# A gated mixer and a soft mixture of experts: both phases in one block, and the mixer's half batches in another order

## The chip, the cores and the metric

One Trainium2 chip, all 8 cores; each core takes 2 of the 16 batch rows and runs the same program. The metric is the device time in microseconds (us) of the slowest core.

## The reference

```python
# x (16, 1024, 256); all float32
xn = layernorm(x)
z = sigmoid(xn @ Wz + bz);  hh = xn @ Wh + bh
h[t] = (1 - z[t]) * h[t-1] + z[t] * hh[t]                  # scan over the 1024 positions
x1 = x + layernorm(h)
n2 = layernorm(x1)
o  = q + mha(q=slot_query (16 slots), k=v=n2, d_W...)      # 16 heads of 16; the dispatch
y_e = (silu(ln_e(o_e) @ W1_e + b1_e) * silu(ln_e(o_e) @ Wg_e + bg_e)) @ W2_e + b2_e   # expert e on slot e, F = 1024
o  = o + y
out = x1 + layernorm(mha(q=n2, k=v=o, c_W...))             # the combine
```

## The kernel before, in words

The work of a core is written as two functions, each with a block of its own: `dispatch_phase` (L217) and `slot_phase` (L779). A block holds one instruction stream per engine; at its end all engines meet before the next block begins. Inside a stream the order is written out by hand, and the engines meet by semaphores.

**The mixer.** A core's 2 rows of 1024 positions are cut in 4 half batches u = 0 to 3 of 512 positions. For each, VectorE takes statistics of x (`stats_x`), GpSimd raises the variance to -0.5 and normalises into n (`norm_x`; VectorE for u = 0), TensorE transposes n (`transposed_x`), ScalarE and VectorE each copy one half out of PSUM (`keep_nT`), TensorE multiplies by Wz and Wh (`projection(u, e)`, e = 0, 1 for the two halves of the 256 features; four 512-column matmuls, which the trace shows as eight entries), ScalarE makes z and 1-z (`gates`), and VectorE forms z*hh and scans it (`recurrence(u, e)`). TensorE transposes h back (`tokens_of_h`), VectorE takes its statistics (`stats_h`), GpSimd makes scale and shift (`norm_h`: a pow, then a small multiply), ScalarE writes the normalised rows into the row buffer y (`normed_h`), and VectorE adds them to x (`residual`). ScalarE sums squares of x1 (`square_x1`; VectorE's `stats_x1` for u = 3), VectorE normalises into n2 (`norm_x1`), TensorE transposes it (`transposed_x1`), both copy (`keep_n2T`), and TensorE forms the dispatch scores against the folded key matrix mk (`scores`). Per batch row there follow a minimum (`smallest`), a shift (`guard`), exponentials, a normalising, transposes (`probabilities`), and the sums over positions (`weighted_sums`), whose result UT VectorE copies (`keep_u`).

PSUM has 8 banks; the tuples TN, PROJ, TH, T2, SC and UT_BANK say which of them each step of each half batch uses, and the extra waits in TensorE's order (`gated`, `kept_n`, `kept2`, y_ready) are for banks that must come free.

**The slots.** From UT, TensorE forms the attention values ao (L1266), VectorE adds a bias in four calls (L1023), TensorE multiplies by Wo (L1273), VectorE adds query and bias to get o (L1027), takes its statistics and normalises it into oln; TensorE transposes oln and o (L1280), VectorE copies the first into hT (L1044), and expert 0's first matmul can start (L1294). `busy(n)` puts n filler products on TensorE whose results nobody reads.

**The experts.** Each expert has three matrices of 1 MB (a page). 23 places hold pages 0 to 22; pages 23 to 47 refill places 0 to 8, each as soon as TensorE has used its old page. SyncE issues all loads in one order: x and the mixer's weights, pages 0 to 16, small packs and the stores of x1, then, as regions of the mixer come free, pages 17, 18, 19 (after the last `probabilities`), and 20 to 22 (after the last `weighted_sums`, L280); after that the refills. Between the experts 12 to 15 TensorE already forms scores of the combine, and after them the late scores, probabilities and outputs follow.

The functions that the diff touches:

## Time and profile before

| what | us |
|---|---|
| median of three timed runs | 255.72 (255.0 to 258.78) |
| the profiled execution, its own time | 253.17 |
| span of its slowest core (core 6) | 250.7 |
| spans of the eight cores | 247.5 to 250.7 |
| TensorE busy | 205.8 (82%) |
| VectorE busy | 135.1 (54%) |
| ScalarE busy | 71.7 (29%) |
| GpSimd busy | 42.3 (17%) |

The profile shows one execution, by its slowest core unless another is named. Times in its rows count from the first instruction of the core. A row of the timeline gives start, duration, engine, the line of the kernel, the operation, output<-inputs, and the idle time of the engine before it with what ended that. PE is TensorE's matmuls, PEld its weight loads, DVE VectorE, ACT ScalarE, POOL GpSimd, SP SyncE. The fourth number of a window's row is the TensorE clock that was granted, as a share of 2.4 GHz.

### The profile page before, as it was taken

To read this page: it belongs to the slowest core of one execution; us is meant where nothing else is said; L and a number is where in the kernel's file an instruction comes from. 1 tells how busy PE (TensorE), PEld (TensorE's weight loads), DVE (VectorE), ACT (ScalarE), POOL (GpSimd) and SP (SyncE) were. 2 spreads that over 40 slices of the span, in tenths; PEclk is the share of its full clock that TensorE was granted. 3 is DMA by queue.
4 is the path that set the end of the run, shared out by engine and by line. 5 is a ranking of instruction groups with operands and counts; after the bars stand their busy time and mean duration, and the time that the engine had idled before them with its cause. 6 is when DMAs were issued, how large, how long until landed. Compare 5 with 4: busy or idle time off the path is not lost.

```text
span 250.6 us, 4433 instructions; the slowest of 8 cores (247.5 to 250.7 us)
## 1 busy us (share of the span) xinstructions
PE 205.8 (82%) x1500; PEld 135.1 (54%) x1500; DVE 135.1 (54%) x332; ACT 71.7 (29%) x164; POOL 42.3 (17%) x81
## 2 busy tenths in 40 slices
PE   0099999985597999797999958769889799899991
PEld 0064564552353688564666625346666576248880
DVE  0588486797793832144555642111555465488443
ACT  0112439385605321201222201010110180225561
POOL 2158220314030000020000000002000002033642
PEclk9999999999569999999999986995999997786999
DMA  6999999999986504297999999999999960000134
GB/s 158 279 380 339 337 335 341 354 343 324 334 310 236 152 0 157 82 268 280 285 322 334 339 344 343 348 343 346 336 360 333 344 242 0 0 0 4 43 124 167
DMA packets 10149, 62.45 MB, mean 249 GB/s; under 512 B 1136, under 2 KB 1136, under 8 KB 3472
## 3 DMA queue, kind: packets, MB, share of 16 engines
q1 hardware_dynamic: 10128, 62.18, 73.4%
q8 instruction: 12, 0.20, 0.3%
q14 instruction: 9, 0.07, 0.1%
HBM read 57.98 MB, written 4.19 MB: 248 GB/s over the span
## 4 chain that ended last, share of the span: by engine, by line
PE 35%; DMA 8%; DVE 7%; issue 4%; ACT 3%; DVEq 1%; POOLq 0%; POOL 0%; SPq 0%; ACTq 0%
PE ps L1294 8%; DMA expert_page<-experts 8%; PE ps L1499 6%; PE ps L1309 4%; PE ps L1394 3%; PE ps L1375 3%; DVE sg L1056 2%; ACT sg L925 2%; PE ps L1484 2%; PE ps L1326 2%; DVE hg L1062 2%; PE ps L1257 1%; DVE hgT L1067 1%; PE ps L1468 1%; PE ps L1466 1%
## 5 line engine op out<-in xcount | busy, mean ns | idle before, releaser
L1294 PE MATMUL ps<-expert_page,hT 128*32 128x256 f32 x512 | 34.6, 412 | 5.9 <-DMA expert_page<-experts 5.4
L925 ACT ACTIVATE sg<-sg 128x512 f32<-128x512 f32 x16 | 10.1, 630 | 82.2 <-DVE sg L1056 82.2
L683 PE MATMUL ps<-nT,w 128*128 128x512 f32 x64 | 31.6, 645 | 0.3 <-DVE nT L488 0.3
L1294 PEld LDWEIGHTS ps<-expert_page,hT 128*32 128x32 f32 x512 | 19.3, 116 | 17.1 <-issue 10.8
L1056 DVE TENSOR_TENSOR sg<-ps,bias 128x512 f32<-128x512 f32 x16 | 11.0, 689 | 23.3 <-PE ps L1294 23.2
L1309 PE MATMUL ps<-expert_page,hgT 128*32 128x256 f32 x256 | 18.0, 398 | 6.5 <-DVE hgT L1067 6.5
L667 PE MATMUL ps<-ident,n 128*128 128x128 f32 x64 | 10.0, 311 | 16.1 <-DVE n L479 12.0
L683 PEld LDWEIGHTS ps<-nT,w 128*128 128x128 f32 x64 | 12.8, 208 | 14.5 <-issue 14.5
L706 PE MATMUL ps<-n2T,mk 128*128 128x512 f32 x32 | 17.1, 691 | 3.7 <-DVE n2T L543 2.0
L667 PEld LDWEIGHTS ps<-ident,n 128*128 128x128 f32 x64 | 8.6, 162 | 20.0 <-issue 20.0
L1257 PE MATMUL ps<-n2T,ident 128*128 128x256 f32 x60 | 15.1, 392 | 1.8 <-PEq L246 1.8
L1309 PEld LDWEIGHTS ps<-expert_page,hgT 128*32 128x32 f32 x256 | 8.3, 113 | 14.0 <-issue 11.9
L1499 PE MATMUL ps<-nv,pT 128*128 128x256 f32 x64 | 15.7, 396 | 0.0
L728 PE MATMUL ps<-p_early,n 128*128 128x256 f32 x64 | 14.3, 381 | 0.8 <-ACT p_early L414 0.8
L1062 DVE SCALAR_TENSOR_TENSOR hg<-sg,bias 128x256 f32<-128x256 f32 x16 | 7.8, 484 | 13.2 <-ACT sg L925 13.2
L1257 PEld LDWEIGHTS ps<-n2T,ident 128*128 128x128 f32 x60 | 10.8, 190 | 5.8 <-issue 4.6
L706 PEld LDWEIGHTS ps<-n2T,mk 128*128 128x128 f32 x32 | 6.8, 223 | 12.4 <-issue 12.4
L728 PEld LDWEIGHTS ps<-p_early,n 128*128 128x128 f32 x64 | 12.0, 190 | 2.8 <-issue 1.3
L1499 PEld LDWEIGHTS ps<-nv,pT 128*128 128x128 f32 x64 | 12.4, 202 | 1.6
L1394 PE MATMUL ps<-mA,n2T 128*128 128x192 f32 x64 | 11.7, 326 | 0.0
L460 DVE BATCH_NORM_STATS2 x_st<-xt 128x6 f32<-128x256 f32 x20 | 7.0, 413 | 8.0 <-DMA xt<-x 7.8
L1231 DVE SCALAR_TENSOR_TENSOR xt<-ps,oc_r,xt 128x256 f32<-128x256 f32 x16 | 7.0, 479 | 7.8 <-POOL oc_r L912 7.8
(171 smaller groups left out, 316.4 us busy)
## 6 DMA issues: line engine op xcount, KB each, us to landing
expert_page<-experts SPq DMA_DIRECT2D x48, 1024.0 KB, 21.5
xt<-x SPq DMA_DIRECT2D x4, 512.0 KB, 11.6
x_kept<-xt SPq DMA_DIRECT2D x4, 512.0 KB, 12.8
xt<-x_kept SPq DMA_DIRECT2D x2, 1024.0 KB, 24.4
out<-xt SPq DMA_DIRECT2D x8, 256.0 KB, 2.4
comb_w<-comb_w SPq DMA_DIRECT2D x1, 1155.0 KB, 17.8
w<-mix_w SPq DMA_DIRECT2D x1, 1044.0 KB, 9.9
slot_w<-slot_w SPq DMA_DIRECT2D x1, 786.0 KB, 33.0
```

The costliest lines, as they stand in the source:

```text
L667: last = tr(ps[:, bank + c, j * P:(j + 1) * P], src[:, j, c * P:(c + 1) * P], t.ident[:, :])
L683: last = mm(ps[:, PROJ[u][e] + k, :], w[:, c, e * P:(e + 1) * P], t.nT[:, u % 2, c], start=(c == 0), stop=(c == C - 1))
L706: last = mm(ps[:, SC[u] + m, :], t.mk[:, c, m * P:(m + 1) * P], t.n2T[:, u // 2, c, columns_of(u)], start=(c == 0), stop=(c == C - 1))
L728: last = mm(ps[:, UT_BANK[b], c * HQ:(c + 1) * HQ], t.n2[:, b, j, c * P:(c + 1) * P], p[:, h, j % HT], start=(j == 0 and c == 0), stop=(j ...
L925: a.activation(t.sg[:, q], t.sg[:, q], ACT.Silu).then_inc(sem.ug_silu, 1)
L1056: v.tensor_tensor(t.sg[:, q], ps[:, UG + q, :], t.bias[:, 0:2 * D], ALU.add).then_inc(sem.ug_biased, 1)
L1062: v.scalar_tensor_tensor(t.hg[:, q], t.sg[:, q, 0:D], own[:, e:e + 1], t.sg[:, q, D:2 * D], ALU.mult, ALU.mult).then_inc(sem.hgt_made, 1)
L1257: mm(ps[:, SPARE, 0:D], t.ident[:, :], t.n2T[:, 0, 0, 0:D], start=True, stop=True, skip_group_check=True)
L1294: last = mm(ps[ROWS * j:ROWS * (j + 1), UG + q, n * D:(n + 1) * D], t.hT[:, c, e * ROWS:(e + 1) * ROWS], w[:, c, j * D:(j + 1) * D], start ...
L1309: last = mm(ps[ROWS * j:ROWS * (j + 1), YE, 0:D], t.hgT[:, q, n * 32:(n + 1) * 32], w2[page_of(m)][:, n], start=(e == 0 and n < 4), stop=( ...
L1394: last = mm(ps[:, bank, j * width:(j + 1) * width], t.n2T[:, b, c, (first + j) * P:(first + j + 1) * P], t.mA[:, b, c], start=False, stop= ...
L1499: last = mm(out_tile(i, j), pT[:, i % BUFS, (j * C + c) * P:(j * C + c + 1) * P], nv[:, b, c], start=(c == 0), stop=(c == C - 1), skip_gro ...
```

## The change

What it does, in the order of the time line:

- Both phases are put in one block; the streams of `slot_phase` follow those of `dispatch_phase` without a meeting of the engines. The wait on `zeroed` becomes one on `consts_built`.
- TensorE starts with 16 filler products. Both projections of half batch 0 stand ahead of the transposes of half batch 1, and the key matrix mk is formed right behind those. The following projections, transposes and scores stand in another order with other banks. Six filler products (PAUSE) stand behind `scores(1)`.
- VectorE copies nT of half 0 ahead of the statistics of half 1; the two scans of halves 2 and 3 have other work between them; `residual(1)` stands ahead of the last scan; `stats_h(3)` behind `norm_x1(1)`; `smallest` and `guard` stand elsewhere.
- A second row buffer y1: `normed_h(u)` waits for the residual of u - 2 instead of u - 1.
- The sums UT of a row lie in two banks, one per half of the features, and ScalarE and VectorE each copy one. Silu's table is loaded between the two copies. Page 20 is loaded after the first row's sums.
- In the slots' chain the four bias calls become one; query plus bias are added by TensorE with the identity, ahead of its wait for ao; VectorE takes statistics straight from PSUM, and ScalarE copies o beside it; o is transposed ahead of oln, and other numbers of filler products stand between.

The diff, with the change of indentation left out:

```diff
 AHEAD = 3
+AO_BANK, O_BANK = 1, 5
+WARM, PAUSE = 16, 6
...
     x1_kept = nc.dram_tensor("x1_kept", [B, P, T * D], F32, kind="Internal").ap()
-    dispatch_phase(nc, sem, ps, keep, pages, x, mix_w, slot_w, slot_rows, expert_bias, experts, x1_kept)
-    slot_phase(nc, sem, ps, keep, pages, comb_w, experts, x1_kept, out)
+    with nc.Block() as block:
+        dispatch_phase(nc, block, sem, ps, keep, pages, x, mix_w, slot_w, slot_rows, expert_bias, experts, x1_kept)
+        slot_phase(nc, block, sem, ps, keep, pages, comb_w, experts, x1_kept, out)
 def sbuf_plan(nc):
...
 tensor("y", [P, HT, D], F32, at["rows"])
+tensor("y1", [P, HT, D], F32, at["p_early"] + half)
 tensor("rows", [TOK, 4, D], F32, at["rows"])
...
 sp.dma_start(pages[page_of(m)][:, :], experts[e][:, n * PAGE:(n + 1) * PAGE]).then_inc(arrived(sem, m), 16)
-def dispatch_phase(nc, sem, ps, keep, pages, x, mix_w, slot_w, slot_rows, expert_bias, experts, x1_kept):
+def dispatch_phase(nc, block, sem, ps, keep, pages, x, mix_w, slot_w, slot_rows, expert_bias, experts, x1_kept):
 t = keep
...
 X = t.xt
-TN, PROJ, TH, T2 = (0, 2, 2, 6), ((6, 0), (6, 0), (0, 4), (0, 4)), (2, 6, 6, 4), (2, 2, 2, 6)
-SC = (0, 4, 2, 6)
-UT_BANK = (0, 4)
+TN, PROJ, TH, T2 = (0, 2, 4, 6), ((6, 0), (6, 0), (4, 0), (4, 0)), (2, 6, 6, 4), (2, 2, 2, 4)
+SC = (0, 6, 2, 4)
+UT_BANK, SPARE = (0, 6), 3
+Y = (t.y, t.y1)
 def half(u):
...
     return slice(u % 2 * HS, (u % 2 + 1) * HS)
-with nc.Block() as block:
 @block.sync
...
     load_matrix(sp, sem, pages, 19, experts)
+    sp.wait_ge(sem.u_done, 1)
+    load_matrix(sp, sem, pages, 20, experts)
     sp.wait_ge(sem.u_done, B)
-    for m in range(20, PAGES):
+    for m in range(21, PAGES):
         load_matrix(sp, sem, pages, m, experts)
...
     g.memset(t.mhalf[:, :], -0.5)
-    g.memset(t.zero[:, :], 0.0).then_inc(sem.zeroed, 1)
+    g.memset(t.zero[:, :], 0.0)
     pool.wait_ge(sem.ident_built, 2)
...
     norm_h(1)
+    scale_x1(1)
     norm_h(2)
-    scale_x1(1)
     norm_h(3)
...
         act.wait_ge(sem.h_norm, u + 1)
-        if u:
-            act.wait_ge(sem.x1_ready, u)
+        if u >= 2:
+            act.wait_ge(sem.x1_ready, u - 1)
         for j in range(HT):
-            last = a.activation(t.y[:, j], ps[:, TH[u] + j // 2, (j % 2) * D:(j % 2 + 1) * D], ACT.Identity,
+            last = a.activation(Y[u % 2][:, j], ps[:, TH[u] + j // 2, (j % 2) * D:(j % 2 + 1) * D], ACT.Identity,
                                 scale=t.h_r[:, u, 0, j:j + 1], bias=t.h_r[:, u, 1, j:j + 1])
...
                      ACT.Copy).then_inc(sem.p_kept0, 1)
+    def keep_u(b):
+        act.wait_ge(sem.u_done, b + 1)
+        a.activation(t.UT[:, 0, :, b], ps[:, UT_BANK[b], 0:HQ], ACT.Copy).then_inc(sem.ut_act, 1)
     act.wait_ge(sem.w_loaded, 16)
...
     keep_nT(0)
-    gates(0, [0])
+    gates(0)
     keep_nT(1)
-    gates(0, [1])
-    keep_nT(2)
-    gates(1)
-    keep_nT(3)
     act.wait_ge(sem.mk_done, 1)
     a.activation(t.mk[:, :, :], ps[:, 4, :].rearrange("p (c q) -> p c q", c=C), ACT.Copy).then_inc(sem.mk_kept, 1)
+    gates(1, [0])
+    keep_nT(2)
+    gates(1, [1])
+    keep_nT(3)
     normed_h(0)
...
     gates(2, [1])
-    gates(3)
+    gates(3, [0])
     normed_h(1)
-    a.activation(t.warm[:, :], t.zero[:, :], ACT.Exp)
+    gates(3, [1])
     keep_n2T(0)
     square_x1(1)
+    a.activation(t.warm[:, :], t.zero[:, :], ACT.Exp)
     normed_h(2)
+    keep_n2T(1)
     normed_h(3)
-    keep_n2T(1)
     square_x1(2)
     keep_n2T(2)
+    keep_n2T(3)
     exponentials(0)
-    keep_n2T(3)
     keep_p(0)
...
     keep_p(1)
+    keep_u(0)
+    a.activation(t.warm2[:, :], t.zero[:, :], ACT.Silu)
+    keep_u(1)
 @block.vector
...
         dve.wait_ge(sem.y_ready, u + 1)
-        v.tensor_tensor(X[:, u // 2, half(u)], X[:, u // 2, half(u)], t.y[:, :], ALU.add).then_inc(sem.x1_ready, 1)
+        v.tensor_tensor(X[:, u // 2, half(u)], X[:, u // 2, half(u)], Y[u % 2][:, :], ALU.add).then_inc(sem.x1_ready, 1)
     def norm_x1(u):
...
         dve.wait_ge(sem.u_done, b + 1)
-        v.tensor_copy(t.UT[:, :, :, b], ps[:, UT_BANK[b], :].rearrange("p (c q) -> p c q", c=C))
+        v.tensor_copy(t.UT[:, 1, :, b], ps[:, UT_BANK[b] + 1, 0:HQ]).then_inc(sem.ut_dve, 1)
     stats_x(0)
     norm_x(0)
+    keep_nT(0)
     stats_x(1)
-    keep_nT(0)
-    stats_x(2)
     dve.wait_ge(sem.qT_done, 1)
...
     last.then_inc(sem.qb_built, 1)
-    stats_x(3)
+    stats_x(2)
     recurrence(0, [0])
     keep_nT(1)
+    stats_x(3)
     recurrence(0, [1])
+    dve.wait_ge(sem.mk_done, 1)
+    v.tensor_copy(t.c[:, :], ps[:, 5, 2 * NQ:2 * NQ + 2]).then_inc(sem.c_kept, 1)
     keep_nT(2)
...
     keep_nT(3)
-    dve.wait_ge(sem.mk_done, 1)
-    v.tensor_copy(t.c[:, :], ps[:, 5, 2 * NQ:2 * NQ + 2]).then_inc(sem.c_kept, 1)
     residual(0)
-    recurrence(2)
+    recurrence(2, [0])
     stats_h(1)
+    recurrence(2, [1])
+    norm_x1(0)
     recurrence(3, [0])
-    norm_x1(0)
+    residual(1)
     recurrence(3, [1])
-    residual(1)
     keep_n2T(0)
     stats_h(2)
+    norm_x1(1)
     stats_h(3)
-    norm_x1(1)
+    keep_n2T(1)
     residual(2)
-    keep_n2T(1)
+    smallest(0)
     residual(3)
     stats_x1(3)
-    smallest(0)
     norm_x1(2)
     norm_x1(3)
+    keep_n2T(2)
     smallest(1)
+    keep_n2T(3)
     guard(0)
-    keep_n2T(2)
-    keep_n2T(3)
     smallest(2)
...
     keep_p(0)
-    dve.wait_ge(sem.zeroed, 1)
+    dve.wait_ge(sem.consts_built, 1)
     v.tensor_copy(t.selrow[:, :], t.zero[:, 0:1].to_broadcast([P, P])).then_inc(sem.sel_built, 1)
...
     keep_u(0)
+    dve.wait_ge(sem.ut_dve, 1)
+    v.memset(ps[:, AO_BANK, 0:H // 4 * TOK], 0.0).then_inc(sem.ao_zeroed, 1)
+    dve.wait_ge(sem.slot_loaded, 48)
+    v.tensor_tensor(t.sq_bo[:, :], t.rows[:, 0], t.rows[:, 1], ALU.add).then_inc(sem.sq_made, 1)
     keep_u(1)
...
             for c in range(C):
-                last = mm(ps[:, UT_BANK[b], c * HQ:(c + 1) * HQ], t.n2[:, b, j, c * P:(c + 1) * P],
-                          p[:, h, j % HT], start=(j == 0 and c == 0), stop=(j == T - 1), skip_group_check=True)
+                last = mm(ps[:, UT_BANK[b] + c, 0:HQ], t.n2[:, b, j, c * P:(c + 1) * P],
+                          p[:, h, j % HT], start=(j == 0), stop=(j == T - 1), skip_group_check=True)
         last.then_inc((sem.u_half, sem.u_done)[h], 1)
+    def busy(n):
+        for _ in range(n):
+            mm(ps[:, SPARE, 0:P], t.ident[:, :], t.ident[:, :], start=True, stop=True, skip_group_check=True)
     pe.wait_ge(sem.ident_built, 4)
+    busy(WARM)
     transposed_x(0)
...
     projection(0, 0)
+    projection(0, 1)
     transposed_x(1)
-    projection(0, 1)
-    transposed_x(2, *kept_n(2))
-    projection(1, 0, *gated(1))
-    tokens_of_h(0, *kept_n(3))
-    projection(1, 1, *gated(2))
-    transposed_x(3, *gated(3))
     pe.wait_ge(sem.qb_built, 1)
...
     last.then_inc(sem.mk_done, 1)
-    projection(2, 0, *gated(4))
-    projection(2, 1, (sem.mk_kept, 1), (sem.c_kept, 1))
+    projection(1, 0, *gated(1))
+    transposed_x(2, (sem.mk_kept, 1), (sem.c_kept, 1))
+    tokens_of_h(0, *kept_n(2))
+    projection(1, 1, *gated(2))
+    transposed_x(3, *gated(3))
+    projection(2, 0)
+    projection(2, 1, *gated(4))
     tokens_of_h(1, *kept_n(4))
...
     tokens_of_h(2, (sem.y_ready, 2))
-    tokens_of_h(3, *gated(8))
-    scores(0, *gated(7))
+    tokens_of_h(3, *gated(7))
+    scores(0, *gated(8))
     transposed_x1(1, *kept2(1))
-    scores(1, (sem.y_ready, 4))
+    scores(1, (sem.y_ready, 3))
+    busy(PAUSE)
     transposed_x1(2, *kept2(2))
-    transposed_x1(3, (sem.y_ready, 3))
+    transposed_x1(3, (sem.y_ready, 4))
     scores(2, *kept2(3))
...
     weighted_sums(1, 1)
-def slot_phase(nc, sem, ps, t, pages, comb_w, experts, x1_kept, out):
+def slot_phase(nc, block, sem, ps, t, pages, comb_w, experts, x1_kept, out):
 UG, YE, RES, SPARE = 0, 2, 7, 3
...
 c_wk, c_wv, c_wqT, c_wo = [comb[n].rearrange("p (c n) -> p c n", c=C) for n in ("wk", "wv", "wqT", "wo")]
-slot_query, d_bo, ln_g, ln_b = [t.rows[:, n] for n in range(4)]
+ln_g, ln_b = t.rows[:, 2], t.rows[:, 3]
 w1, wg = [[page[:, :].rearrange("p (c f) -> p c f", c=C) for page in pages] for _ in range(2)]
...
     return ps[:, bank, j * D:(j + 1) * D]
-with nc.Block() as block:
 @block.sync
...
     a = nc.scalar
-    a.activation(t.warm2[:, :], t.zero[:, :], ACT.Silu)
     def silu(e):
...
         last.then_inc(sem.oc_squared, 1)
+    act.wait_ge(sem.o_step, 1)
+    a.activation(t.o[:, :], ps[0:TOK, O_BANK, 0:D], ACT.Copy).then_inc(sem.o_kept, 1)
     for e in range(E):
...
     v = nc.vector
-    v.memset(ps[:, GA, 0:NG * TOK], 0.0).then_inc(sem.ao_zeroed, 1)
-    dve.wait_ge(sem.slot_loaded, 48)
-    v.tensor_tensor(t.sq_bo[:, :], slot_query, d_bo, ALU.add).then_inc(sem.sq_made, 1)
     dve.wait_ge(sem.ao_done, 1)
-    for g in range(NG):
-        last = v.tensor_scalar(t.ao[:, g], ps[:, GA, g * TOK:(g + 1) * TOK], slot["bvp"][:, g:g + 1], None, ALU.add)
-    last.then_inc(sem.ao_kept, 1)
+    v.tensor_tensor(t.ao[:, :, :], ps[:, AO_BANK, 0:NG * TOK].rearrange("p (g t) -> p g t", g=NG),
+                    slot["bvp"].unsqueeze(2).to_broadcast([P, NG, TOK]), ALU.add).then_inc(sem.ao_kept, 1)
     dve.wait_ge(sem.o_done, 1)
-    dve.wait_ge(sem.sq_made, 1)
-    v.tensor_tensor(t.o[:, :], ps[0:TOK, GA + 1, 0:D], t.sq_bo[:, :], ALU.add).then_inc(sem.o_step, 1)
+    v.bn_stats(t.o_st[:, :], ps[0:TOK, O_BANK, 0:D]).then_inc(sem.o_step, 1)
     dve.wait_ge(sem.o_step, 1)
-    v.bn_stats(t.o_st[:, :], t.o[:, :]).then_inc(sem.o_step, 1)
+    v.bn_aggr(t.o_mv[:, :], t.o_st[:, :]).then_inc(sem.o_step, 1)
     dve.wait_ge(sem.o_step, 2)
-    v.bn_aggr(t.o_mv[:, :], t.o_st[:, :]).then_inc(sem.o_step, 1)
-    dve.wait_ge(sem.o_step, 3)
     v.tensor_scalar(t.o_v[:, 0:1], t.o_mv[:, 1:2], EPS, None, ALU.add)
...
     dve.wait_ge(sem.o_var, 1)
+    dve.wait_ge(sem.o_kept, 1)
     v.scalar_tensor_tensor(t.oln[:, :], t.o[:, :], t.o_v[:, 1:2], ln_g, ALU.add, ALU.mult).then_inc(sem.o_step, 1)
-    dve.wait_ge(sem.o_step, 4)
+    dve.wait_ge(sem.o_step, 3)
     dve.wait_ge(sem.o_pow, 1)
...
     dve.wait_ge(sem.ot_done, 1)
-    dve.wait_ge(sem.ht_zeroed, 1)
-    v.tensor_copy(t.hT[:, :, :].rearrange("p c (e n) -> p c e n", n=STEP)[:, :, :, 0:B],
-                  ps[:, GA + 2, 0:C * TOK].rearrange("p (c e b) -> p c e b", c=C, b=B)).then_inc(sem.ht_kept, 1)
-    dve.wait_ge(sem.ot_done, 2)
     for c in range(C):
...
     last.then_inc(sem.ot_kept, 1)
+    dve.wait_ge(sem.ot_done, 2)
+    dve.wait_ge(sem.ht_zeroed, 1)
+    v.tensor_copy(t.hT[:, :, :].rearrange("p c (e n) -> p c e n", n=STEP)[:, :, :, 0:B],
+                  ps[:, GA + 2, 0:C * TOK].rearrange("p (c e b) -> p c e b", c=C, b=B)).then_inc(sem.ht_kept, 1)
     def add_bias(e):
...
         last.then_inc(sem.pick_made, 1)
-        dve.wait_ge(sem.zeroed, 1)
+        dve.wait_ge(sem.consts_built, 1)
         v.tensor_copy(t.crowA[:, :, :], t.zero[:, 0:1].unsqueeze(2).to_broadcast([P, B, H * NA])) \
...
             mm(ps[:, SPARE, 0:D], t.ident[:, :], t.n2T[:, 0, 0, 0:D], start=True, stop=True, skip_group_check=True)
-    busy(2)
     pe.wait_ge(sem.slot_loaded, 48)
     pe.wait_ge(sem.ao_zeroed, 1)
+    pe.wait_ge(sem.ut_act, B)
+    pe.wait_ge(sem.ut_dve, B)
     for g in range(NG):
...
                 h = GH * g + j
-                last = mm(ps[32 * j:32 * j + DH, GA, g * TOK:(g + 1) * TOK], wv[:, c, h * DH:(h + 1) * DH],
+                last = mm(ps[32 * j:32 * j + DH, AO_BANK, g * TOK:(g + 1) * TOK], wv[:, c, h * DH:(h + 1) * DH],
                           t.UT[:, c, h * NQ:(h + 1) * NQ, :].rearrange("p q b -> p (q b)"),
...
     last.then_inc(sem.ao_done, 1)
-    busy(2)
+    pe.wait_ge(sem.sq_made, 1)
+    mm(ps[0:TOK, O_BANK, 0:D], t.ident[0:TOK, 0:TOK], t.sq_bo[:, :], start=True, stop=False, skip_group_check=True)
     pe.wait_ge(sem.ao_kept, 1)
     for g in range(NG):
-        last = mm(ps[0:TOK, GA + 1, 0:D], t.ao[:, g], wop[:, g], start=(g == 0), stop=(g == NG - 1))
+        last = mm(ps[0:TOK, O_BANK, 0:D], t.ao[:, g], wop[:, g], start=False, stop=(g == NG - 1), skip_group_check=True)
     last.then_inc(sem.o_done, 1)
-    busy(7)
-    for n, src in enumerate((t.oln, t.o)):
-        pe.wait_ge((sem.o_ln, sem.o_step)[n], 1)
-        for c in range(C):
-            last = tr(ps[:, GA + 2 + n, c * TOK:(c + 1) * TOK], src[:, c * P:(c + 1) * P], t.ident[0:TOK, 0:TOK])
-        last.then_inc(sem.ot_done, 1)
+    busy(1)
+    pe.wait_ge(sem.o_kept, 1)
+    for c in range(C):
+        last = tr(ps[:, GA + 3, c * TOK:(c + 1) * TOK], t.o[:, c * P:(c + 1) * P], t.ident[0:TOK, 0:TOK])
+    last.then_inc(sem.ot_done, 1)
+    busy(4)
+    pe.wait_ge(sem.o_ln, 1)
+    for c in range(C):
+        last = tr(ps[:, GA + 2, c * TOK:(c + 1) * TOK], t.oln[:, c * P:(c + 1) * P], t.ident[0:TOK, 0:TOK])
+    last.then_inc(sem.ot_done, 1)
     pe.wait_ge(sem.ht_kept, 1)
```

## Rows read from the trace of the kernel before

**Rows 1.** The cores: span, mean granted TensorE clock.
```profile
core 6: 250.7 us, clock 0.924
```

**Rows 2.** The chain of waits, core 6: start, duration (us), what.
```profile
141.01 20.19 DMA expert_page<-experts
```

**Rows 3.** Timeline, core 6, 102 to 117 us: start, duration, engine, line, what, [idle before].
```profile
102.71 0.69 DVE L578 COPY UT<-ps 128x512 f32<-128x512 f32 x1 [5.70 <-PE ps L728]
...
105.44 0.73 PE L1266 MATMUL ps<-UT,slot_w 128*16 128x32 f32 x64
...
106.30 0.73 DVE L1023 TENSOR_SCALAR ao<-ps,slot_w 128x32 f32<-128x32 f32 x4 [1.35 <-PE ps L1266]
...
109.25 0.41 DVE L1027 TENSOR_TENSOR o<-ps,sq_bo 32x256 f32<-32x256 f32 x1 [2.23 <-PE ps L1273]
...
109.77 0.42 DVE L1030 BATCH_NORM_STATS2 o_st<-o 32x6 f32<-32x256 f32 x1
...
113.47 3.66 PE L1294 MATMUL ps<-expert_page,hT 128*32 128x256 f32 x64 [0.50 <-DVE hT L1044]
```

**Rows 4.** SyncE's waits, core 6: total, times, longest (us).
```profile
SPq L280 <- PE ps L728: 7.2, 1, 7.2
```

**Rows 5.** Timeline, core 6, 12 to 55 us.
```profile
12.24 1.73 PE L738 MATMUL ps<-w 128*128 128x16 f32 x8
...
12.69 1.41 DVE L460 BATCH_NORM_STATS2 x_st<-xt 128x6 f32<-128x256 f32 x4 [2.33 <-DMA xt<-x]
...
14.84 0.68 DVE L488 COPY nT<-ps 128x512 f32<-128x512 f32 x1
...
15.66 6.47 PE L683 MATMUL ps<-nT,w 128*128 128x512 f32 x8 [1.69 <-DVE nT L488]
...
22.84 3.60 PE L683 MATMUL ps<-nT,w 128*128 128x512 f32 x8
...
53.11 1.28 DVE L507 TENSOR_TENSOR_SCAN h<-a,h 128x512 f32<-128x512 f32 x1 [0.24 <-DVE h L500]
```

**Rows 6.** Timeline, core 1, TensorE, from 15 us.
```profile
15.79 6.62 PE L683 MATMUL ps<-nT,w 128*128 128x512 f32 x8 [0.29 <-DVE nT L488]
```

**Rows 7.** Timeline, core 6, 56 to 77 us, VectorE and ScalarE.
```profile
56.02 1.41 DVE L460 BATCH_NORM_STATS2 x_st<-ps 128x6 f32<-128x256 f32 x4
...
64.49 1.93 ACT L376 ACTIVATE y<-ps,h_r 128x256 f32<-128x256 f32 x4 [2.31 <-DVE xt L521]
...
66.53 1.23 DVE L521 TENSOR_TENSOR xt<-xt,y 128x1024 f32<-128x1024 f32 x1 [0.17 <-ACT y L376]
...
67.92 1.40 DVE L460 BATCH_NORM_STATS2 x_st<-xt 128x6 f32<-128x256 f32 x4 [0.17 <-DVE xt L521]
...
70.06 1.22 DVE L548 TENSOR_REDUCE mn<-ps 128x2 f32<-128x1024 f32 x1
...
71.20 2.66 DVE L528 TENSOR_SCALAR n<-xt,x_v,x_r 128x256 f32<-128x256 f32 x8
...
75.73 1.29 DVE L543 COPY n2T<-ps 128x512 f32<-128x512 f32 x2
```

**Rows 8.** Core 6: TensorE in the timeline, and windows (busy, clock, DMA share, GB/s).
```profile
63.62 1.94 PE L667 MATMUL ps<-ident,n 128*128 128x128 f32 x8 [3.48 <-DVE n L528]
...
67.26 6.27 PE L706 MATMUL ps<-n2T,mk 128*128 128x512 f32 x8 [1.70 <-ACT n2T L396]
...
76.78 7.11 PE L706 MATMUL ps<-n2T,mk 128*128 128x512 f32 x16 [1.50 <-DVE n2T L543]
...
63.50:67.00 3.50, 1.94 (x8) 0.50 1.01 320
67.00:73.00 6.00, 5.74 (x8) 0.54 1.00 374
```

**Rows 9.** Timeline, core 6, GpSimd, 49 to 60 us.
```profile
49.91 1.02 POOL L321 TENSOR_TENSOR h_r<-h_v,h_r 128x4 f32<-128x4 f32 x1
...
59.90 0.20 POOL L321 TENSOR_TENSOR h_r<-h_v,h_r 128x4 f32<-128x4 f32 x1
```

1800 lines of the change are left out of this document (900 added, 900 removed).

## The prediction

> **What bounds the kernel now.** First the view of the cores: the slowest core is 6 [rows 1], seven others lie within 3.2 us below it, so anything that helps one core only may not show. The profiled execution took 253.17 us, of which the slowest span is 250.7 us and 2.5 us lie around it; the three timed runs have a median of 255.72 us, so I add 2.55 us to a sum made against the profile. Then the chain of waits of the slowest core: from the first expert to 161 us it hangs on the stream of expert pages (one page lands 20.19 us after its issue, because that many pages are in front of it [rows 2]), and the stream can only begin once the first expert has used a page, since 23 pages fill the memory and all later ones refill a used one. After 161 us the chain is compute again, and the change touches nothing there. So the question is one: **when does the first expert's matmul start** (113.47 us [rows 3]), and is the DMA queue empty by then. Whatever moves that moment moves pages, experts and end alike.
>
> **Slot chain and boundary.** From the last copy of UT to the first expert matmul there are 10.8 us [rows 3]. The two blocks end and begin between 102.7 and 105.4: the copy ends at 103.4, and the first product matmul starts at 105.44 after two filler products. In one block the copy is split over two engines, each with half of its 0.69 us, and the matmuls follow about 0.2 us later: 102.71 + 0.35 + 0.2 = 103.25 instead of 105.44, 2.2 us less. Four bias calls of together 0.73 us become one; it costs at least one of them (0.18) and at most all (0.73); I take 0.25, being one call with the four calls' columns: 0.5 less (0 to 0.55). The add of o (109.25) is done by TensorE ahead of its wait, and the statistics start where the add did: 109.77 - 109.25 = 0.5 less. The copy of o by ScalarE (0.4) starts when the statistics end and must be done 1 us later, when aggregate and variance are, so it is hidden; without that cover it would cost 0.4. The four filler products and the transpose of o stand ahead of the transpose of oln on TensorE and, at about 0.24 us per filler entry of this stretch's L1257, end some 0.2 us too late: 0.2 more. Silu's table load goes under the second weighted sum, where ScalarE idles. Sum: **3.0 us less** (2.2 to 3.4).
>
> **Page 20 early.** Pages 20 to 22 now wait for the last weighted sum [rows 4]. Page 20 goes out 7 us sooner, into an idle queue. It gives nothing by itself, but without it the shorter chain would be overtaken: three pages of 1 MB need about 9 us from their issue, and the first expert's first product ends 8.6 us after the last sum; two need about 6. I cost it at nothing and let it keep the chain's gain whole.
>
> **Mixer, first part.** On core 6 the copy of nT waits behind the statistics of x's second piece: it starts at 14.84 though its transposes were done 2.3 us before, and projection 0 starts at 15.66 instead of 13.97, where the qT products end [rows 5]. The new order removes that: 1.7 us earlier. On core 1 the same projection starts at 15.79, only 0.3 us after its qT products [rows 6]: nothing to win. And both projections of the half batch now stand ahead of the second transposes, which ended when the next projection started (22.84) and will end at 23.7 (core 6) to 26.4 (core 1, if its clock rises no sooner), because the eight entries of a projection take 6.47 us at 1.2 GHz and 3.60 us at 2.4 [rows 5]. These transposes start VectorE's long chain, which took 31.5 us to the end of the last scan (53.11 + 1.28) in the old order. In the new one it is a copy, statistics, a recurrence, a copy, a recurrence, statistics, a recurrence, a copy, a wait for the row of half 0, a residual, and then, without a gap, three recurrences with statistics, norm and residual between them: seven recurrences at 2.2, three statistics at 2.2, three copies at 0.65, two residuals at 1.2, a norm at 1.4, and waits of 3.2, 31.0 us. The recurrence therefore ends between 0.8 us earlier and 2.9 later. With the residual of half 1 moved ahead of the last scan (1.2 us less behind it), the third statistics start 0.5 us sooner to 1.7 later; I take **0.3 later** as the slowest core is what counts. The 16 filler products at the start end near 6 us, and TensorE then idles till 10.5 or later; I give them nothing.
>
> **Mixer, second part.** From those statistics (56.02 in the old order) to the third scores (76.78) it takes 20.8 us now [rows 7]. In it VectorE waits: half 3's normalising waits for the residual of half 2, since there is one row buffer (ScalarE starts at 64.49, released by xt), and the last statistics and norms follow the residual at 66.53. With two buffers and the new order the chain is VectorE's work alone: three sets of statistics at 2.14 (67.92 to 70.06), three norms at 1.33 (half of 2.66), a copy at 0.65, two residuals at 1.23 and one minimum at 1.22, 14.7 us, plus 1.0 of remaining waits (for the row of half 3), plus 0.9 for the last copy and its latency: 16.6 us. **4.2 us less.** The minimum and the guard that stood ahead of the copies now follow them, so the exponentials come later against the scores: 7.5 us from scores to probabilities for 7.0, 0.5 more.
>
> **The clock.** TensorE becomes idle where it was not: about 3.0 us ahead of the third half's transposes of h (the scans are late, the projections are not), and about 2.9 us ahead of the transposes of x1's half 2, after the six PAUSE products. In the trace a gap of 3.48 us was followed by the lower clock (granted 0.50, that is 1.2 GHz; the scores' eight entries took 6.27 us), and one of 1.50 us was not (sixteen entries in 7.11) [rows 8]. The new gaps are nearer to 3.48. A fall at the first costs about 1 us on the path (up to 2.5), as the scores of half 0 hide some; one at the second costs about 2.2 (up to 4.3), as transposes and third scores stand on it. Bounds: 0 and 6.8. The slowest of eight cores will likely meet one: I take **2.0**.
>
> **GpSimd.** Its small multiply takes 0.20 us alone and 1.02 beside a scan of VectorE [rows 9]. I counted 1.0 for halves 0 and 1 and 0.2 for 2 and 3. The Trainium skill (SBUF — State Buffer, Who interferes with whom) says that a VectorE instruction with two SBUF inputs blocks a GpSimd one that reads SBUF, whichever comes first holding the port; the trace agrees. By that rule half 3's multiply, next to the residual of half 2, would wait too and the sum be 0.6 us worse; the row with the scan is the only one I have, and the sum goes without.
>
> **Sum.** -3.0 (chain) + 0.3 - 4.2 + 0.5 + 2.0 (mixer) = -4.4 us: 253.17 - 4.4 = 248.8 in a profiled execution, 251.3 as a median.
>
> **Rivals.** (A) *The clock holds*: no core falls in the new gaps, or only where it is hidden. Then -3.0 - 3.4 = -6.4 to -7.2: 249.0. For it: the gap is under 3.48 and the PAUSE products shorten it. (B) *The mixer's order nets nothing*: cores like core 1 lose 1.7 at the start and 2 to 3 to the clock; only the chain's gain is left, less something: 253.5. (C) *Slower*: the lower clock stays for 10 us after each of the two gaps, as the windows show for 63.5 to 72.5. It then costs 2.5 + 4.3 = 6.8 us, and with the start's 1.7 the change is -3.0 + 1.7 - 4.2 + 0.5 + 6.8 = +1.8: 257.5. It decides once low clock on the path costs more than 5 us with a late start, 6.4 with an early one. Against it: the work behind the gaps is closer together than it was. (D) *All better*: filler raises the clock before the first projection, so that 3 us of half speed vanish there as well: 246.5. Against: idle between 6 and 10.5 us.
>
> **Chances.** Forecast 0.45 (249.7 to 253), A 0.27, B 0.13, C 0.07, D 0.08. A median of this kernel tells 2% from no change; 2% below is 250.6 us, 2% above 260.8. Under 250.6 lie A, D and a quarter of the forecast's case: 0.46; above 260.8 only a C that also loses in the late stages: 0.03. The range leaves out most of D and of C: 247.3 to 255.0.
>
> **What would show it.** Right: the first expert matmul 7.6 to 8 us after the last weighted sum (10.9 now); pages 21 and 22 landed by then; no wait of ScalarE's normalising for xt; 16 to 17 us from third statistics to third scores; clock 0.50 in some cores near 54 to 60 and 69 to 75 us. The prediction is wrong if TensorE idles elsewhere (the copy of c behind the second recurrence holds the transposes of half 2, 0.9 us in my schedule), if the DMA queue is not empty at the first expert, or if the experts' stretch after 161 us changes length.

## The result, and the profile after

| kernel | median, us | executions |
|---|---|---|
| before | 255.83 (255.0 to 258.78) | 4 |
| changed | 252.45 (251.88 to 252.63) | 4 |

The ratio is 0.988, with an interval of [0.984, 0.993]: 3.4 us less, 1.2 us above the forecast of 251.3. Timed again later, beside other runs of before, the changed kernel took 252.27 us (249.88 to 259.38, 7 executions) beside 256.94, a ratio of 0.973 [0.969, 0.976]. The two intervals don't meet, so the gain is 1.2% by one timing and 2.7% by the other, 0.7% to 3.1% over both intervals, and not known closer than that. (Some executions run slow on one half of the chip; the ratios leave these out, the medians don't.)

The page and the view of the cores, of the changed kernel; the rows of before are [rows 1]:

```profile
core 0: 241.2 us, clock 0.945
...
core 3: 251.1 us, clock 0.902
...
die 0 (median of its cores): 245.2 us, clock 0.921
die 1 (median of its cores): 245.5 us, clock 0.930
```

The slowest core is no longer one of eight equals. Before, the spans lay within 3.2 us; now within 9.9, and the slowest alone sets the time. Seven cores stand at 246.8 or below. This execution is at the far end: over all executions that the ratios count, the spans of before lie within 2.5 to 7.1 us (mostly 3 to 5), those of the changed kernel within 4.9 to 9.9.

**The slots' chain**, core 3, start and duration in us, then engine and line, to be laid beside [rows 3]:

```profile
102.69 0.40 ACT L427 ACTIVATE UT<-ps 128x256 f32<-128x256 f32 x1 [5.58 <-PE ps L748]
102.70 0.42 DVE L593 COPY UT<-ps 128x256 f32<-128x256 f32 x1 [5.33 <-PE ps L748]
...
103.33 0.72 PE L1284 MATMUL ps<-UT,slot_w 128*16 128x32 f32 x64 [0.74 <-DVE UT L593]
...
104.18 0.29 DVE L1042 TENSOR_TENSOR ao<-ps,slot_w 128x128 f32<-128x128 f32 x1 [1.06 <-PE ps L1284]
...
106.61 0.42 DVE L1045 BATCH_NORM_STATS2 o_st<-ps 32x6 f32<-32x256 f32 x1 [2.14 <-PE ps L1292]
107.11 1.28 ACT L1008 ACT_TABLE_LOAD   x1 [4.02 <-DVE o_st L1045]
...
108.40 0.37 ACT L1008 ACTIVATE o<-ps 32x256 f32<-32x256 f32 x1
108.88 0.47 DVE L1054 SCALAR_TENSOR_TENSOR oln<-o,o_v,rows 32x256 f32<-32x256 f32 x1 [1.27 <-ACT o L1008]
...
109.13 1.99 PE L1274 MATMUL ps<-n2T,ident 128*128 128x256 f32 x8
109.88 0.47 DVE L1057 SCALAR_TENSOR_TENSOR oln<-oln,o_r,rows 32x256 f32<-32x256 f32 x1 [0.53 <-DVE oln L1054]
...
111.06 0.31 PE L1302 MATMUL ps<-ident,oln 32*128 32x32 f32 x2
...
112.01 1.29 PE L1316 MATMUL ps<-expert_page,hT 128*32 128x256 f32 x20 [0.65 <-DVE hT L1066]
```

The two copies of UT, the product 0.6 us behind them, one bias call of 0.29 us and the statistics straight from PSUM are all there. Then a row that the forecast didn't have: ScalarE loads a table (1.28 us) between the statistics and the copy of o, and VectorE idles 1.27 us for it. From the last weighted sum (102.2) to the first expert it is 9.8 us on every core of this execution; it was 11.2 or 11.3 on seven cores of before (12.8 on core 4, where the clock fell to 0.50 at 104.3). (Both count from the last start of a sum, 0.4 us ahead of the point from which the forecast has 10.9 now and 7.6 to 8 after; by this count it forecast 8.0 to 8.4.) That is 1.4 to 1.5 us less, for 3.0.

**The mixer's second part**, core 3, to be laid beside [rows 7]:

```profile
58.96 1.41 DVE L475 BATCH_NORM_STATS2 x_st<-ps 128x6 f32<-128x256 f32 x4
...
65.64 1.23 DVE L536 TENSOR_TENSOR xt<-xt,y 128x1024 f32<-128x1024 f32 x1
66.35 0.57 POOL L327 TENSOR_TENSOR h_r<-h_v,h_r 128x4 f32<-128x4 f32 x1
...
67.07 1.93 ACT L382 ACTIVATE y<-ps,h_r 128x256 f32<-128x256 f32 x4 [1.05 <-POOL h_r L327]
...
71.66 1.50 PE L755 MATMUL ps<-ident 128*128 128x128 f32 x12
...
74.45 1.06 PE L687 MATMUL ps<-ident,n 128*128 128x128 f32 x8 [1.29 <-DVE n L543]
...
76.84 7.03 PE L726 MATMUL ps<-n2T,mk 128*128 128x512 f32 x16
```

From the third statistics to the third scores it takes 17.9 us, for 20.8 before and 16.6 forecast. Half 3's normalising (67.07) waits for GpSimd, no longer for xt. Core 3 is one of the better here: over the eight cores the stretch takes 17.6 to 19.4 us, where before it took 20.8 on every one.

**Where the time went.** The comparison with the first profile of before misleads, as a second profile of the same kernel shows. Windows of core 6 in the first and in the second profile of before; after the stretch and its length come the busy times of TensorE, its weight loads, VectorE, ScalarE and GpSimd, then the granted clock:

```profile
30.00:37.00 7.00, 7.00 (x38) 4.59 (x36) 5.44 (x14) 2.37 (x4) 1.43 (x2) 1.00 0.98 335
...
52.00:60.00 8.00, 6.73 (x32) 4.01 (x32) 7.22 (x19) 5.51 (x15) 1.10 (x2) 1.00 1.00 346
60.00:68.00 8.00, 2.81 (x10) 2.07 (x10) 5.28 (x15) 5.44 (x14) 2.48 (x5) 0.64 0.99 323
```

```profile
30.00:37.00 7.00, 7.00 (x23) 3.55 (x22) 4.09 (x13) 2.16 (x4) 0.81 (x1) 0.81 1.00 342
...
52.00:60.00 8.00, 7.44 (x32) 4.38 (x31) 6.62 (x10) 5.13 (x10) 0.64 (x2) 0.81 1.02 337
60.00:68.00 8.00, 4.04 (x12) 1.57 (x10) 6.30 (x26) 3.94 (x12) 3.62 (x6) 1.00 0.97 327
```

There is a third level of the granted clock, 0.81, and all four cores of a die have it at about the same times. It stands in 13 of the 14 profiles taken of this kernel's versions, for 9 to 45 us of the span, and in the first profile of before nowhere. So the forecast was made on a luckily quick mixer; the 2.55 us that it added between profile and median make up for that in its total, not in its terms. Medians over the eight cores, read from the first and last start of each line:

| profile | last weighted sum starts | first expert starts | span, median of cores | span, slowest |
|---|---|---|---|---|
| before, first | 101.7 | 113.3 | 249.5 | 250.7 |
| before, again | 106.2 | 117.6 | 253.1 | 253.9 |
| changed, first | 100.2 | 110.0 | 245.2 | 251.1 |
| changed, again | 101.7 | 111.8 | 247.9 | 249.5 |

Like beside like (the two "again", same chip), the weighted sums end 4.5 us sooner and the first expert starts 5.8 us sooner. Of that the median core keeps 5.1 and the slowest 4.4. The forecast's sum was 4.4 too, out of other terms, as the same time cut in stretches shows (means of the eight cores, us):

| stretch | before, first | before, again | changed, first | changed, again | forecast |
|---|---|---|---|---|---|
| start to the third statistics of h | 55.5 | 59.7 | 55.7 | 57.2 | +0.3 |
| from there to the third scores | 20.8 | 20.8 | 18.3 | 18.4 | -4.2, and most of the clock's +2.0 |
| from there to the last weighted sum | 25.4 | 25.7 | 25.7 | 26.0 | +0.5 |
| from there to the first expert | 11.4 | 11.3 | 9.8 | 10.0 | -3.0 |

The missing 0.81 sits in the first row: by the first profiles it gained nothing, by the second 2.5 us.

### The profile page after: what moved, and what is told of

The parts are those of the page before. It is cut to its first block, busy times and chain, and to the rows that moved or that the text cites. A ratio compares the mean times of both kernels' runs of the same rounds, so it can differ in the third digit from the quotient of the medians.

```text
span 251.1 us, 4494 instructions; the slowest of 8 cores (241.2 to 251.1 us)
## 1 busy us (share of the span) xinstructions
PE 214.6 (85%) x1534; PEld 143.1 (57%) x1534; DVE 133.2 (53%) x328; ACT 74.3 (30%) x168; POOL 43.3 (17%) x81
## 4 chain that ended last, share of the span: by engine, by line
PE 65%; DVE 11%; DMA 10%; issue 5%; ACT 4%; POOL 2%; DVEq 1%; POOLq 0%; SPq 0%; ACTq 0%
PE ps L703 13%; PE ps L1316 9%; DMA expert_page<-experts 7%; PE ps L1521 6%; PE ps L748 6%; PE ps L1331 4%; PE ps L1274 3%; PE ps L1416 3%; PE ps L687 3%; PE ps L726 3%; PE ps L1397 2%; DMA xt<-x 2%; DVE x_st L475 2%; PE ps L1506 2%; PE ps L1348 2%
## 5 line engine op out<-in xcount | busy, mean ns | idle before, releaser
L1316 PE MATMUL ps<-expert_page,hT 128*32 128x256 f32 x512 | 35.3, 404 | 6.2 <-DMA expert_page<-experts 5.5
L703 PE MATMUL ps<-nT,w 128*128 128x512 f32 x64 | 33.8, 686 | 0.0
L703 PEld LDWEIGHTS ps<-nT,w 128*128 128x128 f32 x64 | 13.6, 220 | 15.7 <-issue 15.7
L726 PE MATMUL ps<-n2T,mk 128*128 128x512 f32 x32 | 15.9, 649 | 2.2 <-ACT n2T L402 2.2
L1274 PE MATMUL ps<-n2T,ident 128*128 128x256 f32 x48 | 14.3, 445 | 0.0
L1274 PEld LDWEIGHTS ps<-n2T,ident 128*128 128x128 f32 x48 | 9.9, 219 | 3.9 <-issue 2.5
## 6 DMA issues: line engine op xcount, KB each, us to landing
expert_page<-experts SPq DMA_DIRECT2D x48, 1024.0 KB, 20.8
xt<-x SPq DMA_DIRECT2D x4, 512.0 KB, 10.5
```

The lines of the kernel that those rows point to most:

```text
L703: last = mm(ps[:, PROJ[u][e] + k, :], w[:, c, e * P:(e + 1) * P], t.nT[:, u % 2, c], start=(c == 0), stop=(c == C - 1))
L726: last = mm(ps[:, SC[u] + m, :], t.mk[:, c, m * P:(m + 1) * P], t.n2T[:, u // 2, c, columns_of(u)], start=(c == 0), stop=(c == C - 1))
L1274: mm(ps[:, SPARE, 0:D], t.ident[:, :], t.n2T[:, 0, 0, 0:D], start=True, stop=True, skip_group_check=True)
L1316: last = mm(ps[ROWS * j:ROWS * (j + 1), UG + q, n * D:(n + 1) * D], t.hT[:, c, e * ROWS:(e + 1) * ROWS], w[:, c, j * D:(j + 1) * D], start ...
```

## The experiments

All were timed beside the kernel before on the same chip; its medians were 256.57, 256.94 and 257.45 us in the three groups (e1 to e4; the changed kernel again with e5 to e7; e8 to e10).

**One part at a time.** e1 is the changed kernel with the old mixer: order, banks, one row buffer, no WARM or PAUSE. e2 is the kernel before with the new mixer and its own two blocks and slots' chain.

```diff
-            busy(WARM)
...
-            projection(0, 1)
             transposed_x(1)
+            projection(0, 1)
...
-            busy(PAUSE)
```

> Only the slots' part of the change: one block, the UT sums in two banks and copied by two engines, Silu's table early, page 20 early, the shorter chain; the mixer in its old order, with one row buffer and no filler. Forecast's theory (chain 3.0 us, mixer 1.4 us): 252.8 us against 255.8 before, first expert matmul 7.7 us after the last weighted sum instead of 10.9. Rival (the mixer's order nets nothing or loses on the slowest core, the chain carries all): as the changed kernel or better, 251.8 to 252.6 us. If the chain's gain is swallowed by the page stream: 254 us or more.

> Only the mixer's part: new order, banks, second row buffer and fillers; two blocks, the old slots' chain, pages 20 to 22 together. Forecast's theory: 254.4 us. Rival (nothing on the slowest core): 255.5 to 256.5 us, with the eight spans spread over 6 us or more, because cores whose x lands late run both first projections at the lower clock ahead of the second transposes; the cores with the early x end 5 us or more below the same cores of before.

| kernel | median, us | ratio to before | last weighted sum | from it to the first expert |
|---|---|---|---|---|
| e1, chain alone | 255.78 (255.15 to 258.54) | 0.996 [0.994, 0.998] | 106.0 | 9.8 to 10.9 |
| e2, mixer alone | 251.72 (250.43 to 253.41) | 0.981 [0.977, 0.985] | 101.4 | 11.2 to 11.3 |

The mixer's order carries nearly all of it: the last sums start 4.6 us sooner than in e1 and 4.8 sooner than in the second profile of before, where the forecast had 3.4 for the work and 1.4 with the clock. Neither time came out as expected: e1's is 3 us above 252.8, e2's 2.7 below 254.4. The two ratios multiply to 0.977, near the 0.973 of the changed kernel's later timing, so by that one the halves add up; the 0.988 of its first timing stays unexplained. The chain brings 1.4 us on the four cores of e1 where the clock stays up, 0.3 to 1.1 on the others, and 0.8 us in the median of the times. On cores 0 and 1 the clock falls just there. TensorE of e1's core 0, and its windows:

```profile
111.66 2.87 PE L1271 MATMUL ps<-n2T,ident 128*128 128x256 f32 x8
...
115.54 1.93 PE L1313 MATMUL ps<-expert_page,hT 128*32 128x256 f32 x16 [0.66 <-DVE hT L1063]
```

```profile
113.00:116.00 3.00, 2.34 (x14) 1.25 (x16) 0.30 (x2) 0.00 (x0) 0.00 (x0) 0.50 0.03 3
```

The eight filler entries take 2.87 us for 1.99, and the first expert runs at 1.2 GHz. TensorE had been idle 1.79 us shortly ahead of them, for the late copy of o; the same 1.79 us stand in the changed kernel's core 3, where no fall followed, so that wait alone doesn't decide it. The expectation had 254 us or more for a chain whose gain is swallowed by the page stream. The time is there, but the rows speak against that cause: the DMA share is 0.03 when the first expert starts.

**The table load.** e5 puts the call that loads Silu's table behind the join of the two streams, at the head of the slots' one, instead of between the two copies of UT. e10 does the same and takes two of four filler products away ahead of the transposes of oln.

```diff
-            a.activation(t.warm2[:, :], t.zero[:, :], ACT.Silu)
             keep_u(1)
...
+        a.activation(t.warm2[:, :], t.zero[:, :], ACT.Silu)
         act.wait_ge(sem.o_step, 1)
         a.activation(t.o[:, :], ps[0:TOK, O_BANK, 0:D], ACT.Copy).then_inc(sem.o_kept, 1)
...
-        busy(4)
+        busy(2)
```

> The changed kernel with the small Silu call moved from between ScalarE's two copies of UT to the head of ScalarE's stream in the slots' part. In the changed kernel's trace a table load of 1.28 us stands between the statistics and ScalarE's copy of o, although a Silu table had been loaded 11 us earlier; the copy of o, the normalised rows, the transposes and expert 0 wait for it. Theory 1 (the load belongs to the first activation behind the join of the two streams, so an activation there takes it off the chain): load at about 0.1 us after the second copy of UT, from last weighted sum to first expert 1.2 to 1.6 us less than the 9.8 of the changed kernel, and 1 to 1.5 us off the time. Theory 2 (the load is brought on by the Copy behind the Silu): a load stays ahead of the copy of o, no difference.

> The changed kernel with Silu's table loaded at the head of the slots' stream of ScalarE (as in e5_table, 249.4) and with two filler products for four between the transposes of o and of oln. Theory: in e5_table the filler ended 0.5 us after oln was ready; with two it ends ahead of it, and the first expert starts 0.5 us sooner, 8.0 us after the last weighted sum for 8.5: 248.9. Rival: the filler held the clock; without two of it cores fall to 0.50 ahead of the first expert and the kernel takes 0.5 to 1 us longer than e5_table: 250 to 250.5.

ScalarE of e5, core 6, and the end of the chain of e10, core 0:

```profile
103.73 1.28 ACT L1006 ACT_TABLE_LOAD   x1
...
107.75 0.37 ACT L1008 ACTIVATE o<-ps 32x256 f32<-32x256 f32 x1 [2.53 <-DVE o_st L1045]
```

```profile
107.83 1.13 PE L1274 MATMUL ps<-n2T,ident 128*128 128x256 f32 x4
108.76 0.47 DVE L1057 SCALAR_TENSOR_TENSOR oln<-oln,o_r,rows 32x256 f32<-32x256 f32 x1 [0.53 <-POOL o_r L902]
...
109.38 0.28 PE L1302 MATMUL ps<-ident,oln 32*128 32x32 f32 x2 [0.42 <-DVE oln L1057]
...
110.31 2.53 PE L1316 MATMUL ps<-expert_page,hT 128*32 128x256 f32 x41 [0.66 <-DVE hT L1066]
```

The load now lies under TensorE's work, and the Copy behind the Silu call brings no load with it: theory 1 holds and theory 2 doesn't. From the last weighted sum to the first expert it is 8.5 to 8.9 us in e5 (8.5 on six cores) and 8.1 to 8.3 in e10, for 9.8. In e10 TensorE waits for oln and no longer oln for TensorE. Times: e5 249.44 us (249.25 to 251.25), ratio 0.971 [0.969, 0.974]; e10 250.0 (247.3 to 252.23), ratio 0.969 [0.962, 0.975]. Against the changed kernel's 0.973 [0.969, 0.976] neither is told apart by its ratio; the chain is, on all eight cores. By median and ratio they are the fastest two versions, which isn't shown against the changed kernel.

**The filler at the start.** e3 leaves the 16 products (WARM) out, e6 puts 24 in.

> The changed kernel without the 16 filler products at the start. Forecast's theory (the filler gives nothing, TensorE idles until x): 252.4 us as with it. Rival 1 (it raises the clock in cores whose x lands early, and these keep it): their first projections take 6 us and not 3.5 each, the fastest spans grow from 241 to 244 or more, the slowest stays near 252: same median. Rival 2 (the filler helps to bring on the granted clock of 0.81 that stands in the changed kernel's rows from 23 to 58 us): no row at 0.81, the slowest core 1 to 3 us sooner, 250 to 251 us.

> The changed kernel with 24 filler products at the start for 16. With 16 TensorE is at the higher clock from about 8 us, idles from 9.0 until x is normalised (11 to 12.4 us), and in seven of eight cores falls to 0.50 between 10 and 14 us. Theory 1 (the filler is worth what the first projections save at the higher clock, and 16 are too few): no core at 0.50 before 20 us, last scan 2 us earlier on most cores, 1.5 to 2.5 us off the time. Theory 2 (with all cores at the higher clock at once the granted clock goes to 0.81 sooner and for longer): gain under 0.5 us, or none. Theory 3 (the filler delays the first transposes): up to 1 us slower.

TensorE's first rows, of the changed kernel's core 0, of its core 3, and of e3's core 3:

```profile
10.97 1.06 PE L687 MATMUL ps<-ident,n 128*128 128x128 f32 x8 [1.88 <-DVE n L494]
...
12.98 7.10 PE L703 MATMUL ps<-nT,w 128*128 128x512 f32 x16 [0.15 <-DVE nT L503]
```

```profile
12.38 1.94 PE L687 MATMUL ps<-ident,n 128*128 128x128 f32 x8 [3.35 <-DVE n L494]
...
15.67 8.80 PE L703 MATMUL ps<-nT,w 128*128 128x512 f32 x16
```

```profile
10.76 1.94 PE L687 MATMUL ps<-ident,n 128*128 128x128 f32 x8 [10.76 <-DVE n L494]
...
14.06 9.82 PE L703 MATMUL ps<-nT,w 128*128 128x512 f32 x16
```

The filler does raise the clock. Core 0, whose x came early, idled 1.88 us behind it and kept full speed: transposes in 1.06 us, two projections in 7.10. Core 3 idled 3.35 us and fell back, but rose again sooner than the core without filler: 8.80 for 9.82. Over all cores but core 0 the two projections take 8.5 to 9.8 us in the two profiles with the filler and 8.8 to 10.0 in e3, so this gain is small and the ranges overlap. e3 took 253.75 us (251.61 to 254.94), ratio 0.987 [0.984, 0.991], with its last weighted sums at 103.4. The clock of 0.81 stands in it all the same, for 20 to 45 us of each core: rival 2 falls. With 24 products six of eight cores keep the clock through the first projections, and the last weighted sums start at 99.5; yet e6 took 251.5 (250.24 to 253.47), ratio 0.979 [0.974, 0.983], no better than 16. So the filler is worth about 2 us (e3 beside e4 below, which differs from the changed kernel in page 20 alone and ran in the same group: 253.75 for 251.6 us, last sums at 103.4 for 101.6), and more of it shows no gain in the time.

**Page 20, and one transpose's place.** e4 sends page 20 out with 21 and 22 again. e7 puts the transposes of half batch 1 back between the projections of half batch 0, and ScalarE's copy between the gates.

> The changed kernel with page 20 loaded behind the last weighted sum, with 21 and 22, as before. Forecast's theory: three pages take 9 us from their issue and the first product of the first expert ends 8.6 us after the sum, so refills start up to 0.5 us later and the time is 252.5 to 253. Rival (the stream is bound by the refills' release alone): 252.4, no difference. Rival (the stream of pages after it is one megabyte longer): 3 us slower, 255.4.

> The changed kernel with the transposes of half 1 between the two projections of half 0, as before (and ScalarE's copy of them between the gates). Theory 1 (on cores whose x lands late both projections run at the lower clock ahead of these transposes, which start VectorE's chain): last scan 1 to 2 us earlier on the latest cores, 1 to 2 us off the time, spans closer together. Theory 2 (the transposes then wait for GpSimd's n, TensorE idles where it did not, the clock falls): same or up to 1 us slower.

e4: 251.6 us (250.71 to 252.1), ratio 0.981 [0.978, 0.983]. The changed kernel wasn't timed in the same group; e4's ratio lies between its 0.973 and 0.988, so no loss shows and a small one can't be ruled out. Windows of e4's core 3 and of the changed kernel's, the DMA share being the second number from the end:

```profile
112.00:114.00 2.00, 1.48 (x28) 1.13 (x32) 0.23 (x1) 0.00 (x0) 0.00 (x0) 1.00 0.97 360
114.00:116.00 2.00, 2.00 (x43) 1.26 (x32) 0.69 (x1) 0.63 (x1) 0.00 (x0) 1.00 0.76 291
```

```profile
112.00:114.00 2.00, 1.99 (x39) 1.47 (x43) 0.00 (x0) 0.00 (x0) 0.00 (x0) 1.00 0.00 0
114.00:116.00 2.00, 1.68 (x32) 0.90 (x24) 1.09 (x2) 0.63 (x1) 0.00 (x0) 1.00 0.28 66
```

Page 20 early only makes the queue empty sooner: with it the queue idles for about 4 us from 111 on, without it hardly at all. The first refill is asked for 1.2 us after the first expert's start in both. First that request on core 3 of the changed kernel, then on core 3 of e4. The last row is e4's page 22, issued there at 104.03; its last number is the us from issue to landing:

```profile
113.18 0.33 SPq L218 DMA_DIRECT2D expert_page<-experts  x1
```

```profile
113.69 0.33 SPq L218 DMA_DIRECT2D expert_page<-experts  x1
...
expert_page<-experts SPq DMA_DIRECT2D x1, 1024.0 KB, 13.2
```

So in e4 page 22 lands at 117.2, 3.6 us behind that request. It is late on seven of e4's eight cores, by up to 4.2 us, and early on all eight cores of both profiles of the changed kernel, by 0.3 to 3.5 us. The first refill itself lands 7.3 us after the first expert's start in e4, for 6.6 and 7.1 (medians). The stream is overtaken, as the forecast feared, and the time doesn't show it.

e7: 251.7, ratio 0.979 [0.975, 0.983], with the last weighted sums at 101.1 for 101.7. The last scan ends 1.1 us earlier in the mean of its profile, as theory 1 has it, but the time isn't shorter.

**The second row buffer and PAUSE.** e8 goes back to one row buffer, e9 leaves the six products behind `scores(1)` out.

```diff
-    Y = (t.y, t.y1)
+    Y = (t.y, t.y)
...
-            if u >= 2:
-                act.wait_ge(sem.x1_ready, u - 1)
+            if u:
+                act.wait_ge(sem.x1_ready, u)
```

> The changed kernel with one row buffer: normed_h(u) waits for the residual of u - 1 again, all else as changed. Theory: in the new order half 3's normalising is released by GpSimd's small multiply, which ends 0.2 us after the residual of half 2 in the changed kernel's profile, so the second buffer is worth 0 to 0.4 us: 252 to 252.7 beside 252.3 of the changed kernel. Rival: the wait for xt that stood in the old order comes back in several places at once (halves 1 to 3), 1 to 2 us: 253.3 to 254.3.

> The changed kernel without the six filler products (PAUSE) behind scores(1). They lie in TensorE's idle time, so that the only thing they can do is to keep the clock. Theory: without them the idle time ahead of the transposes of half 2 grows from 2.9 to about 4.5 us, the granted clock stands at 0.50 from there to the third scores on nearly all cores, and the kernel takes 1 to 2 us longer: 253.3 to 254.3. Rival: it falls as often with them as without, and the time stays at 252.3 within 0.4.

> The kernel before once more, profiled beside the changed ones. Theory: the third granted clock (0.81) belongs to the chip at work and not to the change, so it stands in some stretches of this profile too, and the last weighted sum starts near 105 us on the cores that have it, for 101 to 102.5 in the first profile. The execution takes 255 to 259 us. Rival: 0.81 is a consequence of the change; then the profile shows only 1.00 and 0.50, as the first one did.

e8, core 0:

```profile
63.86 1.23 DVE L536 TENSOR_TENSOR xt<-xt,y 128x1024 f32<-128x1024 f32 x1
64.57 0.57 POOL L327 TENSOR_TENSOR h_r<-h_v,h_r 128x4 f32<-128x4 f32 x1
65.29 1.93 ACT L382 ACTIVATE y<-ps,h_r 128x256 f32<-128x256 f32 x4 [1.05 <-POOL h_r L327]
```

The same spacing, the same releaser and the same 1.05 us of idle as with two buffers. Whoever frees the buffer, GpSimd's small multiply ends later. So it is for all four halves on all eight cores; the idle ahead of half 1's normalising is 0.05 us longer, those ahead of halves 2 and 3 are the same. e8 took 253.55 us (251.36 to 260.02), ratio 0.978 [0.972, 0.984]. The median lies where the rival had it, but the wait for xt that the rival needs stands nowhere, the ratio's interval overlaps that of the changed kernel, and the last weighted sums start at 101.4 for 101.7. The medians of before differ by 1.6 us between groups (255.83 to 257.45), so 1.3 us between two groups' medians decide nothing.

e9, core 3, beside the same stretch of the changed kernel's second profile, core 3:

```profile
71.91 3.65 PE L687 MATMUL ps<-ident,n 128*128 128x128 f32 x16 [4.40 <-DVE n L543]
```

```profile
66.37 1.50 PE L755 MATMUL ps<-ident 128*128 128x128 f32 x12
70.93 1.06 PE L687 MATMUL ps<-ident,n 128*128 128x128 f32 x8 [3.06 <-DVE n L543]
72.42 1.89 PE L687 MATMUL ps<-ident,n 128*128 128x128 f32 x8 [0.42 <-DVE n L543]
```

Without PAUSE TensorE idles 4.25 to 4.63 us on the four cores of die 0 (2.55 to 4.39 on the others), and on all eight the sixteen transposes run at half speed or nearly (3.43 to 3.65 us); with it, here, 3.06 us, and the first eight still run at full. From the third statistics to the third scores it takes 18.9 to 19.1 us on every core without PAUSE and 17.9 to 18.7 with it (means 18.9 and 18.4). The time: 253.26 us (251.54 to 254.74), ratio 0.982 [0.976, 0.988], 1.0 us above the changed kernel in the median with intervals that overlap. The theory's mechanism shows in the rows, at about 0.5 us; its price in the time isn't resolved. The second profile of before answers its question: 0.81 stands in it for 30 to 34 us on each core.

## Why the prediction was right or wrong

**Total.** The median came out within the range, on the right side, 1.2 us above the forecast. That it came so near is partly luck: the chain gave 1.5 us less than forecast and the work of the mixer's second part 1.3 less, the first part and the clock gave more. Of the signs named, the empty queue, the end of the wait for xt and a clock of 0.50 in some cores near 54 to 60 and 69 to 75 us came; 7.6 to 8 us to the first expert and 16 to 17 us for the second part did not.

**Slots' chain, forecast -3.0: wrong in size.** 1.4 to 1.5 less was measured. The failed step is "the copy of o by ScalarE ... is hidden": the copy itself (0.37) is, but the first activation of the slots' stream brings a table load of 1.28 us with it, though Silu's table had been loaded at 95.61, between the two copies of UT, and only the second of these ran since. (The trace names no table, but the experts' Silus run on the one loaded at 107.11: the next load is at 202.37.) In the kernel before the load was out of the way: the slots' stream began with the call at L919, whose load ran at 104.37 beside other work. The change took just that call away from there, and I followed the call and not the place. e5 moves it and gets 1.3 back: 2.7 less than before. The last 0.3 is the filler, which I had counted as 0.2 too late and which ends some 0.6 us after oln in e5; e10 halves it. Then the chain takes 8.2 us, 3.0 less than before, the size I had summed. The Trainium skill's page "ScalarE activation tables: per-element evaluation and per-set limits", section Table sets in the compiler and the runtime, says that the table loads are placed per block; the load at the first activation behind the join of two streams agrees with that. The Trainium skill's page "ScalarE: Activation LUTs", section What ACT_TABLE_LOAD costs, puts the load itself at 1283 ns; the trace has 1.28 us.

**Mixer, second part, forecast -4.2: the mechanism right, the size 1.3 too large where the clock holds.** 17.9 us for 16.6, on core 3 as on every core without a fall on the path. The waits measure 1.5 us where I took 1.0 (1.11 for y, 0.17 and 0.22), and each set of statistics with its aggregates takes 2.2 to 2.6 us for 2.14. Part of it is GpSimd: the multiply beside the residual took 0.57 us and ended when the residual did, for 0.20 alone [rows 9], so 0.37 later and not 0. The rule of the Trainium skill that I left out of the sum (SBUF — State Buffer, Who interferes with whom) held; its 0.6 by my reckoning was 0.4.

**Second row buffer: a cause I named wrongly.** I put the wait for xt [rows 7] among what the second buffer removes. In the new order one buffer serves as well (e8): the order removes the wait, since GpSimd's multiply ends after the residual. (It ends 0.05 us after the residual. If that multiply took its 0.20 us alone, it would end some 0.3 us ahead of the residual, and the second buffer could be worth that much: an estimate from the rows above, which no run tests.)

**Mixer, first part, forecast +0.3 with the filler at nothing.** The filler isn't nothing: it gives core 0 both projections at full speed, and e3 without it is 2 us slower. I reasoned that idle time between 6 and 10.5 us would undo it. The products ended at 7.6 to 9.1 us, not near 6, so the idle time was shorter (1.9 to 4.6 us). On seven of eight cores the clock falls all the same, and still those cores come back to full speed somewhat sooner than without it. Rival D was this mechanism; it holds on one core in eight, and so can't show in the slowest. The new order helps here too: the third statistics start at 59.3 us in e1 (old order), 58.1 in e3 (new order, no filler) and 56.7 in e4 (with filler), in means over the cores, all in one group. That is 1.2 us less by the order and 1.4 by the filler, for 0.3 more. Nor do the bounds follow from the terms: 23.7 + 31.0 is 54.7, which is 0.3 later than the old end of 54.39 and not 0.8 earlier. Which of the summed pieces was too long stays open.

**The clock, forecast +2.0: the falls come, their price was too high.** The first gap, ahead of the third half's transposes of h, is 1.24 us for 3.0 on the four cores of die 0, whose last projections ran at 0.81 and so ended later; on cores 6 and 7, whose last projections ran at full speed, it is 2.65. Cores 4 and 7 fall there. The second gap is 1.2 to 3.5 us for 2.9 (1.29 on core 3, 2.91 on core 0, 3.06 in the rows beside e9's). On cores 2 and 3 half speed comes earlier, in the second scores (5.29 us for 3.67 on core 3), for which nobody waits. On four cores in the first profile and five in the second it meets the transposes behind the gap, and there the stretch takes 18.4 to 19.4 us for 17.9. The failed step is the price of a fall at the second gap: 2.2 us in the sum, mostly 0.8 by these rows, 0.4 to 0.5 in the mean of the cores. On core 3, the slowest, it is rival A's case, a fall where it is hidden; on half of the cores it is the forecast's case at a third of its price. The lower clock that before had in the same place [rows 8] is no further gain, since it lies inside the 20.8 us that the second part's term replaced.

**What I had no term for.** Clock 0.81, which makes eight entries of a projection take 4.38 to 4.47 us for 3.60, and the spread between cores. In the changed kernel each core meets its own falls to 0.50, ahead of the mixer's end and again late: core 3 has 0.71 as the mean clock between 161 and 180 us, where core 0 has 0.91, and takes 139.1 us from first expert to end for 135.9. That the late falls are the cause isn't shown: core 6 of before has 27 us at 0.50 after 140 us, as many as core 3 of the changed kernel, and takes 137.2. A median core gained 5.1 us like beside like, the slowest of eight 4.4.

**Page 20: the overtaking is there, its price isn't.** I had 9 us for three pages from their issue; in e4 they took 9.8 to 14.7, and so on seven cores page 22 came in after the first refill had been asked for. That no loss shows in the time (251.6 us) suggests that the first refills have some slack; where it lies no run shows.

## What to carry to other kernels

Where two instruction streams of ScalarE are joined, look for the table load at the first activation behind the join, and put a call there under somebody else's work; a load made ahead of the join didn't count. Profile the kernel before at least twice on all cores before costing a matmul stretch: one profile may miss a clock level that another has (0.81 here, with the last weighted sums 4.5 us later). When a new sum replaces a whole stretch, whatever slowed the old one is already in the difference. A gain counted on one core can be cut by the slowest of eight once the cores no longer move together, so read the spread of spans beside the median.

## What the runs showed of the hardware

**A third granted clock.** All cores of a die go to 0.81 together, mostly for some 15 us at a time, in the dense stretches of the mixer (25 to 40 and 45 to 60 us on die 0 in e3). The Trainium skill, "TensorE: Matmul & The Clock Gate", Part 1, tells of a peak-current limiter that takes a whole die to 13/16 when several of its cores run dense matmuls, and holds it while the load lasts. The level and its being shared by a die agree. That it holds doesn't: between the two stretches, from 40.4 to 44.4 us, the clock is 1.00 on all four cores with TensorE busy for all 4.00 us, and one of the 14 profiles has no 0.81 at all.

**Full clock in the record isn't always full clock.** Until the first change is recorded the column shows 1.00: in e3's core 3 the windows from 10 to 24 us say 1.00 while eight transposes take 1.94 us, 1.06 at full speed. The durations decide.
